# Where x1 @ Wx + b joins the recurrence's sum: in PSUM ahead of the product, or by an add on VectorE after it

### What is the reference?

```python
# layer 0
ys = cond * (1 / sqrt(512))
d = rsqrt(einsum('bi,io->bo', ys * ys, W0 * W0) + 1e-8)
x1 = x + einsum('bsi,io->bso', x * ys[:, None, :], W0) * d[:, None, :]
# layer 1: the state starts as cond
xw = einsum('ntd,dh->nth', x1, Wx) + b
def step(prev_h, xw_t):
    next_h = tanh(xw_t + prev_h @ Wh)
    return next_h, next_h
out = x1 + hs            # hs: the 512 states
```

### What does the change do?

Before a step's product, VectorE copies xwb of that step into the PSUM bank that the product will use (`seed`), one step ahead, once tanh has read the bank's old content. The product then has `start=False` for all its matmuls, so that they add to what is in the bank, and waits for the copy as well as for the state. The add behind the product is gone, and tanh waits for the product itself. Two products at the very start write both banks once with `start=True`. The last `add_bias` of a window moves from step 14 to 13, the last transpose of xwb from step 15 to 14, and one transpose of the output from step 14 to 15.

```diff
@@ scalar
             def tanh(n, t):
-                act.wait_ge(z_summed, STEPS * n + t + 1)
+                act.wait_ge(z_product, STEPS * n + t + 1)
                 nc.scalar.activation(h_r[:, t % 2], z[t % 2][:, 0:128], ACT.Tanh).then_inc(h_done, 1)
...
-                    if live(nxt) and t in (10, 11, 12, 14):
-                        add_bias(nxt, {10: 0, 11: 1, 12: 2, 14: 3}[t])
+                    if live(nxt) and t in (10, 11, 12, 13):
+                        add_bias(nxt, t - 10)
@@ vector
+            def seed(n, t):
+                if t == 0:
+                    dve.wait_ge(xwb_turned, NC * n + NC)
+                if STEPS * n + t < 2:
+                    dve.wait_ge(z_marked, 2)
+                else:
+                    dve.wait_ge(h_done, STEPS * n + t - 1)
+                nc.vector.tensor_copy(z[t % 2][:, 0:128], xwb[:, n % 2, t]).then_inc(z_seeded, 1)
+
             def window(n):
                 far, ahead, nxt = n + 3, n + 2, n + 1
                 for t in range(STEPS):
-                    dve.wait_ge(z_product, STEPS * n + t + 1)
-                    if t == 0:
-                        dve.wait_ge(xwb_turned, NC * n + NC)
-                    nc.vector.tensor_tensor(z[t % 2][:, 0:128], z[t % 2][:, 0:128], xwb[:, n % 2, t],
-                                            ALU.add).then_inc(z_summed, 1)
+                    if t < STEPS - 1:
+                        seed(n, t + 1)
+                    elif live(nxt):
+                        seed(nxt, 0)
                     if live(far):
                         max_step(far, t)
                     dve.wait_ge(h_done, STEPS * n + t + 1)
...
-                    if t in (9, 10, 14):
-                        turn_out(n, {9: 0, 10: 1, 14: 2}[t])
-                    if live(nxt) and t in (11, 12, 13, 15):
-                        turn_xwb(nxt, {11: 0, 12: 1, 13: 2, 15: 3}[t])
+                    if t in (9, 10, 15):
+                        turn_out(n, {9: 0, 10: 1, 15: 2}[t])
+                    if live(nxt) and t in (11, 12, 13, 14):
+                        turn_xwb(nxt, t - 11)
...
+            seed(0, 0)
             for n in range(NB):
                 window(n)
@@ tensor
             def chain(n, t):
+                pe.wait_ge(z_seeded, STEPS * n + t + 1)
                 pe.wait_ge(h_turned, STEPS * n + t + 1)
...
                         mm = nc.tensor.matmul(z[t % 2][G * j:G * j + G, 0:128], h_t[:, (t - 1) % STEPS, k],
-                                              wh_sb[:, k, 128 * j:128 * j + 128], start=(k == 0), stop=(k == NC - 1))
+                                              wh_sb[:, k, 128 * j:128 * j + 128], start=False, stop=(k == NC - 1),
+                                              skip_group_check=True)
                 mm.then_inc(z_product, 1)
...
+            for i in range(2):
+                for j in range(NJ):
+                    mm = nc.tensor.matmul(z[i][G * j:G * j + G, 0:128], ys2[:, 0], w0_sq[:, 0, 128 * j:128 * j + 128],
+                                          start=True, stop=True)
+                mm.then_inc(z_marked, 1)
```

More of the change, by code:

```diff
@@ L178, in build @@
         z_product = sem("z_product")
-        z_summed = sem("z_summed")
+        z_marked = sem("z_marked")
+        z_seeded = sem("z_seeded")
         h_done = sem("h_done")
```

### Where does the old version spend its time?

The page is one execution under the profiler, slowest core; times in us unless marked ns, Lnnn a source line. Parts: engine busy times, 40 slices in busy tenths (PEclk is TensorE's granted clock), DMA queues, the critical chain, the costliest instruction groups (busy, mean ns, idle before and its releaser), DMA issues.

```text
span 1182.0 us, 64016 instructions
## 1 busy us (share of the span) xinstructions
PE 1144.7 (97%) x28896; PEld 770.4 (65%) x28896; DVE 749.5 (63%) x2315; ACT 469.3 (40%) x1037; POOL 769.4 (65%) x636
## 2 busy tenths in 40 slices
PE   4889999999999999999999999999999999999986
PEld 1356666666666666666666666666666666666654
DVE  5556666666666666666666666666666666665443
ACT  1353444443444444343444344444434344433421
POOL 0576676776676776667677667677766767766721
PEclk9999999999999999999999999999999999999999
DMA  9312222222222222222222222222222222210111
GB/s 200 61 40 55 67 66 66 65 66 54 60 71 69 66 58 66 58 65 66 66 68 63 58 56 72 67 66 59 63 60 64 66 67 65 66 30 22 38 39 47
DMA packets 148890, 74.48 MB, mean 63 GB/s; under 512 B 15876, under 2 KB 147080, under 8 KB 148616
## 3 DMA queue, kind: packets, MB, share of 16 engines
q1 hardware_dynamic: 148040, 69.34, 24.4%
q10 hardware_dynamic: 576, 1.05, 0.4%
HBM read 36.77 MB, written 33.55 MB: 59 GB/s over the span
## 4 chain that ended last, share of the span: by engine, by line
PE 91%; DVE 3%; POOL 2%; issue 1%; ACT 1%; DMA 1%; SPq 0%; POOLq 0%; DVEq 0%
PE z L747 37%; PE xw_ps L673 27%; PE y_ps L673 27%; DMA x_in<-in_x_dram 1%; POOL xs L368 0%; POOL x_t L357 0%; POOL wx_lo L351 0%; DVE xmax L440 0%; DVE x_t L426 0%; ACT h_r L287 0%; DVE z L526 0%; DVE h_t L533 0%; ACT x_hi L301 0%; POOL o_t L378 0%; DVE xs L586 0%
## 5 line engine op out<-in xcount | busy, mean ns | idle before, releaser
L747 PE MATMUL z<-wh_sb,h_t 128*32 128x128 f32 x16384 | 542.3, 273 | 11.7 <-DVE h_t L533 11.7
L747 PEld LDWEIGHTS z<-wh_sb,h_t 128*32 128x32 f32 x16384 | 421.5, 109 | 162.9 <-DVE h_t L533 162.7
L287 ACT ACTIVATE h_r<-z 128x128 f32<-128x128 f32 x512 | 141.1, 276 | 621.3 <-DVE z L526 621.3
L526 DVE TENSOR_TENSOR z<-z,xwb 128x128 f32<-128x128 f32 x512 | 153.4, 300 | 304.4 <-PE z L747 304.4
L361 POOL TENSOR_TENSOR x_lo<-x_s,x_hi 128x512 f16<-128x512 f32 x124 | 144.1, 1162 | 179.3 <-ACT x_s L303 179.3
L378 POOL TENSOR_TENSOR o_t<-h_t,x_t 128x512 f32<-128x512 f32 x128 | 163.8, 1280 | 120.8 <-DVE h_t L533 96.0
L533 DVE STREAM_TRANSPOSE h_t<-h_r 128x128 f32<-128x128 f32 x512 | 159.6, 312 | 99.4 <-ACT h_r L287 99.4
L673 PE MATMUL y_ps<-xs_hi,w_hi 128*32 128x512 f16 x2176 | 211.2, 379 | 0.0
L673 PE MATMUL xw_ps<-x_hi,wx_lo 128*32 128x512 f16 x1984 | 197.9, 379 | 0.0
L673 PE MATMUL xw_ps<-x_hi,wx_hi 128*32 128x512 f16 x1984 | 197.9, 379 | 0.0
L673 PE MATMUL xw_ps<-x_lo,wx_hi 128*32 128x512 f16 x1984 | 197.9, 379 | 0.0
(11 more groups left out here) (78 smaller groups left out, 811.4 us busy)
## 6 DMA issues: line engine op xcount, KB each, us to landing
out_dram<-o_r SPq DMA_DIRECT2D x512, 64.0 KB, 1.8
x_in<-in_x_dram SPq DMA_DIRECT2D x448, 64.0 KB, 2.3
x_in<-in_x_dram SPq DMA_DIRECT2D x16, 256.0 KB, 9.5
w_sb<-in_L_cond_weight_dram ACTq DMA_DIRECT2D x4, 256.0 KB, 4.5
wx_sb<-in_L_cond_Wx_dram SPq DMA_DIRECT2D x4, 256.0 KB, 8.9
wh_sb<-in_L_cond_Wh_dram SPq DMA_DIRECT2D x4, 256.0 KB, 8.8
cond_r<-in_cond_dram SPq DMA_DIRECT2D x4, 16.0 KB, 3.7
bias_r<-in_L_cond_b_dram SPq DMA_DIRECT2D x1, 2.0 KB
```

The source lines that it names most:

```text
L287: nc.scalar.activation(h_r[:, t % 2], z[t % 2][:, 0:128], ACT.Tanh).then_inc(h_done, 1)
L526: nc.vector.tensor_tensor(z[t % 2][:, 0:128], z[t % 2][:, 0:128], xwb[:, n % 2, t], ALU.add).then_inc(z_summed, 1)
L747: mm = nc.tensor.matmul(z[t % 2][G * j:G * j + G, 0:128], h_t[:, (t - 1) % STEPS, k], wh_sb[:, k, 128 * j:128 * j + 128], start=(k == 0), ...
```

### How long did it take before?

| what | before |
|---|---|
| median of 3 runs | 1183.84 us |
| the profiled execution, its own time | 1184.04 us |
| its span | 1182.0 us |
| TensorE matmuls busy | 1144.7 us (97%) |
| VectorE, ScalarE, GpSimd busy | 749.5, 469.3, 769.4 us |
| the add on VectorE (line 526) | 153.4 us, 512 times, 300 ns each |
| tanh on ScalarE (line 287) | 141.1 us, 512 times, 276 ns each |
| the state's transpose on VectorE (line 533) | 159.6 us, 512 times, 312 ns each |
| granted TensorE clock, mean | 0.997 |

### What happened to the run time?

The kernel now needs 0.84% less time.

The changed kernel took 1173.32 us (median of 4 runs, 1172.84 to 1175.13), the kernel before 1183.82 us (median of 4, 1182.33 to 1184.61). The ratio is 0.9916, 95% interval 0.9898 to 0.9933: faster by 10.5 us, and the spans of the two profiled executions, 1182.0 and 1171.5 us, differ by the same.

A forecast was written before the change was run, and what follows sets the result against it. TensorE's own stream was taken to set the pace in middle steps, at 2.17 us a step. Gains of 5.8, 4.5 and 0.3 us summed to 10.6 us, hence 1173 us, between 1167.5 and 1178.

The forecast's parts named there:

- The middle steps: Steps filled by six passes: filler just covers the state's round trip, so the product starts no earlier; they give nothing.
- The 18 steps with too little filler: Last window and last two steps of the one before: TensorE idles 0.43 us before each product; 5.8 us less.
- the 0.32 us a step: Predicted shortening of each step in the last window and in the last two steps of the one before.
- The late tanh once a window: ScalarE's scaled copy of x1 delays tanh; all comes earlier, 0.15 us gets hidden; 30 windows make 4.5 us.
- The first step: The first step of the recurrence: claimed to give 0.3 us.
- The other side: TensorE takes second wait and accumulation badly: 0.04 us more in each of 512 steps, about 1194 us; slower, chance 0.04.

### Why was the prediction right?

**The cause.** The kernel got faster, from 1183.8 to 1173.3 us, because the add on VectorE (0.30 us and a hand-over) left the round trip of the state (product, tanh, transpose, next product), and because there were two places where that round trip, and not TensorE's stream of products and filler passes, set the pace. Shown by putting an add of the same shape back between product and tanh, its result used by nobody, with all else of the change kept and TensorE waiting once a step as before: 1183.8 us, ratio to the kernel before 0.9996 (0.9986 to 1.0006). The accumulation in PSUM, the lighter copy and the changed order of work are all in that kernel and bring nothing by themselves; the order alone, put into the kernel before, gave a ratio of 1.0002 (0.9992 to 1.0012).

**The middle steps give nothing: right.** The prediction held that six filler passes just cover the round trip, so that a product can't start earlier. In both traces an ordinary middle step is 0.87 us of product and 1.29 us of filler. Before, the state was turned 0.09 us ahead of its product there, where the hand-over alone takes 0.06; now it is turned 0.41 us ahead.

**The 18 steps with too little filler, 5.8 us predicted: right in kind, too large.** They give 4.2 us in the trace; with the change made in these steps alone the kernel took 1180.2 us, ratio 0.9964 (0.9950 to 0.9977). The mis-sized term is the 0.32 us a step. It measured 0.25 us (2.16 to 1.91 us a step): the change takes an add out of the round trip and puts a second wait of TensorE into it. That wait, for the copy, is met long before, and still the product whose state has just come is delayed by 0.08 us. With this wait left out (VectorE's own order, copy ahead of transpose, covers it), the steps are 1.82 us. With a second wait that is always met put into the kernel before, that kernel slows to 1215.4 us, ratio 1.0259 (1.0239 to 1.0280). A smaller loss the prediction put at nothing: with the third transpose of the output moved to the last step of a window, the end behind the last tanh takes 6.77 us instead of 6.29, and 6.78 in the kernel before with the moves alone. The 17 spacings between the 18 products save 4.3 us and the last tanh comes some 0.35 us sooner after its product; less this 0.5 us, that is the 4.2.

**The late tanh once a window, 4.5 us predicted: right, a little small, and half of its reason was off.** Once a window ScalarE is still making the scaled copy of x1 when it could take tanh, and the next product starts late. The middle of the trace is 5.5 us shorter; 0.17 us a window instead of the 0.15 read off is most of that. The prediction said that everything comes earlier and the delay is hidden. The order holds, the delay itself stays: ScalarE still keeps tanh waiting, 1.36 us after the product's start where 1.14 is usual, because its scaled copy of x1 comes earlier by as much as the product's result does. It is hidden because the state is now turned 0.21 us before its product is due; of that the hand-over takes 0.15 us, so that it is hidden by a narrow margin.

**The first step, 0.3 us: right.** The first window, which ScalarE and GpSimd hold up, is 0.25 us shorter: in the chain of waits before, an add of 0.31 us stands between the first product and its tanh, and after it does not. Another 0.55 us lies ahead of the first product and was not predicted. The start differs by up to 1.6 us between traces, with the granted clock; at one and the same granted clock it is about half a microsecond earlier in the kernels that copy ahead from the first step, and why stays open.

**The sum: in part luck.** The prediction added up to 10.6 us and 10.5 was measured. That is nearer than its terms are: 1.6 us too much in the 18 steps was made up by 1.0 us too little in the middle and by the 0.55 us at the start.

**The other side: it came close.** The way to a slower end was that TensorE would take the second wait badly in each of 512 steps, 0.04 us each, 1194 us. The wait is worse than that, 0.08 us. What kept it out of the other 494 steps is the slack that the add's departure made: with the add put back in the path and the second wait kept, the kernel took 1211.7 us, ratio 1.0232 (1.0217 to 1.0247), and with the add put back and one wait 1183.8. Without that slack the second wait would have cost 28 us, over two and a half times what the change won.

### What carries over to other kernels?

In a loop where a stream of filler covers a round trip, ask which of the two is longer by their durations, stretch by stretch: a shorter round trip pays only where the filler runs out or where another engine makes it late, and those places have to be counted one by one. Count the waits in the round trip like work: a second one still costs there, even if it is always met, so let an order that the producing engine keeps anyway stand in for it. Slack on the covered side has a use of its own; here it hides a tanh that is 0.2 us late each window, and a wait, without removing either.

### What did the runs show of the hardware?

A second wait of TensorE is not free, even when it has long been met: ahead of a product whose state has just come it takes the step from 2.16 to 2.24 us (from 1.82 to 1.91 with the copy ahead), and the gap between transpose and product in the chain of waits from 0.04 to 0.14 us. It makes an instruction more: the changed kernel has 64,559 instructions, and 64,048 with 511 of these waits left out. The Trainium skill, "Perfetto Trace Analysis", section "Identifying Dependency Chains", says that an instruction that waits on several engines may get extra semaphore instructions ahead of it for the further conditions. The counts agree: with a wait for ScalarE put ahead of the one for VectorE, the kernel before goes from 64,016 to 64,527. In the changed kernel both waits are for VectorE, and the 511 are there too.

The trace also shows why the time is not hidden. It is not the met wait that stands on the extra instruction but the wait for the state: the instruction has the source line of that wait (line 754), and the weight load behind it carries the wait for the copy. In all 511 steps it starts 0.04 us after the end of the state's transpose and takes 0.05 us; in the last window, for example, the transpose ends at 1144.39, the instruction runs from 1144.43 to 1144.48, and the weight load starts at 1144.51. In the kernel before with a second wait put in, the 511 extra instructions stand there in the same way. With one wait, the weight load carries the wait for the state itself and starts 0.05 us after the transpose instead of 0.12, which is most of the 0.08 us. In both kernels the wait for the state is written second; whether the other order would hide the cost, no run tried.

Products that add onto what VectorE wrote into the bank take no longer than products that start a sum: 273 ns a matmul in both kernels, and 0.87 us for the 32 of a step behind filler.
